# Attention phase of a four-layer graph network: the node mask moves from ScalarE to VectorE, and one VectorE multiply covers all products

**Profiler page.** One profiled execution on the slowest core, in us unless ns is written; L12 is line 12 of the kernel. 1 busy time (PEld: TensorE's weight loads), 2 busy tenths in 40 slices (PEclk: granted clock), 3 DMA queues, 4 the chain that ended last, 5 costly groups with the idle time before them and its releaser, 6 DMA issues. The chain is left out here.

```text
span 22363.1 us, 294022 instructions
## 1 busy us (share of the span) xinstructions
PE 16380.0 (73%) x71478; PEld 10824.2 (48%) x71478; DVE 15419.9 (69%) x29314; ACT 8252.3 (37%) x26230; POOL 14026.5 (63%) x12485
## 2 busy tenths in 40 slices
PE   3000047777776899999999999977888677777666
PEld 2000024444444566665555555555555555555555
DVE  4500476666664699999999999975555466664777
ACT  0000001111111477777777777754444322222111
POOL 0777735555662577778888887767777577773000
PEclk9999998888886899999999999989999899998666
DMA  3111123333333233333333333334555544443000
GB/s 150 51 52 52 35 63 98 98 98 98 98 98 72 80 96 96 96 96 95 96 96 96 96 96 96 96 81 136 144 145 143 129 114 115 114 114 82 9 9 10
DMA packets 1677628, 2038.35 MB, mean 91 GB/s; under 512 B 738646, under 2 KB 1178186, under 8 KB 1666966
## 3 DMA queue, kind: packets, MB, share of 16 engines
q0 software_dynamic: 550672, 962.87, 18.3%
q1 hardware_dynamic: 1106630, 999.26, 14.3%
q10 hardware_dynamic: 20160, 74.11, 0.8%
HBM read 1376.36 MB, written 658.69 MB: 91 GB/s over the span
## 5 line engine op out<-in xcount | busy, mean ns | idle before, releaser
L1678 POOL DMA_INDIRECT att_from_src<-table_src,att_records x1808 | 2430.3, 1344 | 723.0 <-issue 535.9
L1449 POOL DMA_INDIRECT rad_gathered<-table,rad_records x1808 | 1794.9, 993 | 1662.5 <-DMA rad_records<-records 1088.0
L1678 POOL DMA_INDIRECT att_from_dst<-table_dst,att_records x1808 | 2346.4, 1298 | 550.8 <-issue 548.7
L662 PE MATMUL lin_total<-lin_terms,lin_same_node 128*128 128x320 f32 x7232 | 2092.5, 446 | 423.2 <-issue 276.2
L778 PE MATMUL mes_total<-mes_terms,mes_same_node 128*128 128x272 f32 x7232 | 1871.8, 416 | 638.1 <-DVE mes_terms L742 636.7
L715 POOL DMA_INDIRECT mes_terms<-h,mes_records x1808 | 1908.3, 1055 | 610.6 <-issue 524.2
L605 POOL DMA_INDIRECT lin_gathered<-table,lin_records x1808 | 1908.6, 1056 | 603.4 <-issue 510.0
L375 POOL DMA_INDIRECT records<-bucket_records,bucket_place_i x1616 | 1717.3, 1063 | 685.9 <-issue 492.4
L778 PEld LDWEIGHTS mes_total<-mes_terms,mes_same_node 128*128 128x128 f32 x7232 | 1412.6, 200 | 1097.1 <-DVE mes_terms L742 626.5
L662 PEld LDWEIGHTS lin_total<-lin_terms,lin_same_node 128*128 128x128 f32 x7232 | 1379.3, 195 | 1136.2 <-issue 535.0
L647 ACT ACTIVATE lin_terms<-lin_gathered,lin_records 128x160 f32<-128x160 f32 x3616 | 1201.3, 414 | 1302.1 <-DMA lin_gathered<-table,lin_records 1249.5
(11 more groups left out here) (321 smaller groups left out, 42900.9 us busy)
## 6 DMA issues: line engine op xcount, KB each, us to landing
sums<-lin_sums SPq DMA_DIRECT2D x452, 320.0 KB
sums<-mes_sums SPq DMA_DIRECT2D x452, 272.0 KB
att_row<-features_ordered SPq DMA_DIRECT2D x452, 256.0 KB
sums<-rad_sums SPq DMA_DIRECT2D x452, 192.0 KB
features_ordered<-rad_turned SPq DMA_DIRECT2D x452, 166.0 KB
att_rbf<-features_ordered SPq DMA_DIRECT2D x452, 160.0 KB
rad_records<-records SPq DMA_DIRECT2D x452, 128.0 KB
att_records<-records SPq DMA_DIRECT2D x452, 128.0 KB
```

Of the source, the lines that this page charges most:

```text
L662: last = nc.tensor.matmul(total[b % 2][:, k, 0:HALF], eq[:, b % 2, g, :], terms[:, b % 2, g, 2 * k:2 * k + 2, :].rearrange("p k w -> p (k ...
L1449: pool.indirect_dma_start(out=rows_g[:, b, g, :], out_offset=None, in_=e.tab0[:, :], in_offset=bass.IndirectOffsetOnAxis(ap=rec[:, b, g, S ...
L1678: pool.indirect_dma_start(out=to[:, c, g, :], out_offset=None, in_=table[:, :], in_offset=bass.IndirectOffsetOnAxis(ap=rec[:, b, g, col:co ...
```

**Starting point.**

| what | value |
| --- | --- |
| time, median of 3 (lowest, highest) | 22366.96 us (22364.76, 22387.03) |
| time of the profiled execution | 22364.76 us |
| its span in the trace | 22363.1 us |
| mean granted clock of TensorE | 0.921 |
| busy over the span: PE, DVE, ACT, POOL | 73%, 69%, 37%, 63% |
| the mask's instructions: first and last start | 7496.7 us, 14918.0 us |

**Computes.**

```python
msg_s = (s_n @ Ws_src)[src] + (s_n @ Ws_dst)[dst]          # msg_v likewise, 3 components
w1 = rbf @ W_rbf
m1_s, m1_v = _cg_tp(msg_s, msg_v, y0, y1, w1[...], ...)    # products with edge_attr_4 = (y0, y1)
a = (m1_s @ W_alpha).reshape(e, H, AS_)
a = jnp.where(a > 0, a, 0.2 * a)
a = jnp.sum(a * alpha_dot, axis=-1, keepdims=True)
amax = jax.ops.segment_max(a, dst, num_segments=n)
ex = jnp.exp(a - amax[dst])
den = jax.ops.segment_sum(ex, dst, num_segments=n)
alpha = ex / (den[dst] + 1e-16)
val_s, val_v = ...                                          # sigmoid-gated linear maps of m1
m2_s, m2_v = _cg_tp(val_s, val_v, y0, y1, w2_ss, w2_sv, w2_vs, w2_vv0, w2_vv1)
h = ...                                                     # linear maps of m2, per head
agg = jax.ops.segment_sum(alpha * h, dst, num_segments=n)
```

**Patch.** The mask is made by DVE in one `is_equal` of the lane number and the edge's local number, at the head of the stage that adds the gathered rows; `apart` and its semaphore are gone, and so are the waits for the mask in the record load and ahead of PE's sums. `bring` copies columns 96 to 479 in one plain copy, without the y0 factor, and `scale` multiplies all 20 groups of 32 columns for each tile in one instruction. The edge record already holds y0 at the five positions that were skipped.

```diff
@@ semaphores and tiles
-        eq, apart = sb("same_node", [P, U, G, P]), sb("apart", [P, G, P])
+        eq = sb("same_node", [P, U, G, P])
@@ sync: load
                 after(sp, pp_done, U * i + (b - U + 1))
-                after(sp, cmp_done, U * i + (b - U + 1))
@@ vector: ends
+                dve.wait_ge(rec_loaded[b], 16 * (i + 1))
+                after(dve, sums_done, m - U + 1)
+                nc.vector.tensor_tensor(eq[:, b], spread(e.lane[:, :], 1, G), spread(rec[:, b, :, LOCAL], 2, P),
+                                        ALU.is_equal).then_inc(cmp_done, 1)
                 dve.wait_ge(gathered[c], 32 * G * (q + 1))
@@ vector: scale
-                nc.vector.tensor_tensor(zt[:, :, 0:3], zt[:, :, 0:3], spread(rec[:, b, :, BY:BY + 3], 3, V), ALU.mult)
-                nc.vector.tensor_tensor(zt[:, :, 8:], zt[:, :, 8:], spread(rec[:, b, :, BY + 8:BY + 20], 3, V), ALU.mult)\
+                nc.vector.tensor_tensor(zt, zt, spread(rec[:, b, :, BY:BY + 20], 3, V), ALU.mult)\
                     .then_inc(back_chain, 1)
@@ scalar: same, and its place at the end of the stages
-            def same(b, i):
-                ...
-                for g in range(G):
-                    last = nc.scalar.activation(apart[:, g, :], e.lane[:, :], ACT.Square,
-                                                bias=rec[:, b, g, LOCAL:LOCAL + 1], scale=-1.0)
-                ...
-                nc.scalar.activation(eq[:, b], apart[:, :, :], ACT.Relu, bias=1.0, scale=-FAR).then_inc(cmp_done, 1)
@@ scalar: bring
-                        nc.scalar.mul(to[:, 3 * V:8 * V], o[:, V:6 * V], rec[:, b, t, ATTR:ATTR + 1])
-                        nc.scalar.copy(to[:, 8 * V:3 * D], o[:, 6 * V:3 * D - 2 * V])
+                        nc.scalar.copy(to[:, 3 * V:3 * D], o[:, V:3 * D - 2 * V])
@@ tensor: sums
                 pe.wait_ge(pp_done, m + 1)
-                pe.wait_ge(cmp_done, m + 1)
```

More of the change, by code:

```diff
@@ L1612, in attention_phase @@
         rest_loaded, rest_sent = sem("rest_loaded"), sem("rest_sent")
-        (pool_passed, dve_passed, apart_done, cmp_done, other_done, eqT_done, msg_done, w1_done, f1_chain, m1_done, T_done, evac, al_done, vv_done,
+        (pool_passed, dve_passed, cmp_done, other_done, eqT_done, msg_done, w1_done, f1_chain, m1_done, T_done, evac, al_done, vv_done,
          gate_done, raw_done, lk_done, tv_done, vst_done, tg_done, vvt_done, spread_done, max_done, old_done, diff_done,
@@ L1616, in attention_phase @@
              sem(n) for n in (
-                 "pool_passed", "dve_passed", "apart_made", "compared", "other_made", "same_T_made", "msg_made", "w1_made", "front_chain", "m1_made",
+                 "pool_passed", "dve_passed", "compared", "other_made", "same_T_made", "msg_made", "w1_made", "front_chain", "m1_made",
                  "m1_turned", "m1_copied", "alpha_val_made", "vv_made", "gate_made", "raw_copied", "leaky_made", "tanh_made",
@@ L1846, in same_t @@
                 nc.scalar.activation(eq_t[:, c, :], other[:, c, :], ACT.Relu, bias=1.0, scale=-1.0).then_inc(eqT_done, 1)
-            def same(b, i):
-                m, c, q = U * i + b, b % 2, (U // 2) * i + b // 2
-                act.wait_ge(rec_loaded[b], 16 * (i + 1))
-                after(act, cmp_done, m)
-                for g in range(G):
-                    last = nc.scalar.activation(apart[:, g, :], e.lane[:, :], ACT.Square,
-                                                bias=rec[:, b, g, LOCAL:LOCAL + 1], scale=-1.0)
-                last.then_inc(apart_done, 1)
-                act.wait_ge(apart_done, m + 1)
-                after(act, sums_done, m - U + 1)
-                nc.scalar.activation(eq[:, b], apart[:, :, :], ACT.Relu, bias=1.0, scale=-FAR).then_inc(cmp_done, 1)
             def factor(b, i):
@@ L1908, in values @@
                 nc.scalar.activation(vst[:, c, :], tv[:, :], ACT.Copy, bias=1.0).then_inc(vst_done, 1)
-            pipeline(act, macros, (0, bring(range(G))), (1, values), (0, factor), (0, exps), (1, same_t), (1, same), depth=U)
+            pipeline(act, macros, (0, bring(range(G))), (1, values), (0, factor), (0, exps), (1, same_t), depth=U)
         @block.tensor
```

**Effect.** Run time went up by 1.2%.

The changed kernel takes 22644.49 us (median of 4 runs, 22622.0 to 22652.1) against 22371.07 us (22364.76 to 22387.03). That is 273 us slower. Over all 19 executions of the changed kernel (22622.0 to 22696.01 us) the ratio is 1.0125, with a 95% interval of 1.0112 to 1.0137. The profiled execution, 22696.01 us, is the slowest of the 19, so shares of its trace add up to more than the timed difference.

What follows compares the result with a forecast made beforehand. DVE replaces PE as the attention phase's bound: 0.41 us bare excess plus 0.14 us kept idle is 0.55 us a batch, times 452 is 250 us, 22367 + 250 = 22617 us; predicted 22615 us, range 22530 to 22770 us.

Steps and rivals of the forecast that it cites:

- PE bounds the phase before the change: Attention phase, batch of 16.46 us: PE busy 98.5%, DVE 95.3%; DVE idles 0.78 us, mostly 0.62 us waiting for PE's radial weights.
- The prices of VectorE's new work: On DVE per batch: mask compare of 512 elements 0.68 us; fused scaling of 2560 elements 2.82 us, 0.51 us more.
- VectorE's whole work: DVE's work per attention batch rises by 1.19 us, from 15.68 to 16.87 us.
- The slope of 1.04 ns an element: DVE's cost per added element, said to come from the 384-element (0.55 us) and 640-element (0.81 us) tensor_tensor.
- VectorE then stops waiting for PE and PE waits for VectorE: DVE no longer waits for radial weights (113.6 us over 182 batches); PE waits for weighted values, before in 26 batches only.
- the work taken from ScalarE is worth almost nothing: Taking the mask and one of two copies per tile from ACT gains almost nothing; it ends no long DVE wait.
- 0.14 us of idle would stay: DVE idle per batch not caused by PE (gathers at L1741, accumulator at L1734), kept on top of its work.
- The model as a whole: In the attention phase DVE's summed work becomes the bound: 0.55 us more a batch, 250 us over 452; chance of slower 0.94.

**Why the prediction's number was right and its account was not complete.**

The kernel got 273 us slower (22371.07 to 22644.49 us, ratio 1.0125), where 248 us were forecast. The main cause is the work that VectorE gained: one compare for the mask, and one multiply of 2560 elements in place of two of 384 and 1536. It costs in two ways, told apart by leaving out of both kernels the scatters that GpSimd makes on the side for the last layer. Without them a batch of the attention phase takes 16.822 us instead of 16.438 us, 0.384 us more, because VectorE becomes full (2993.83 us busy of 3000 us). The whole rise is 0.693 us by the traces and 0.60 us by the launch times (273 us over 452 batches). The other 0.22 to 0.31 us appear only with the scatters, because GpSimd becomes the engine that sets the period: a gather that starts during VectorE's long multiply of two SBUF operands ends 0.82 us behind it, and the change made that multiply 2.82 us long instead of 1.75 us.

**That PE bounds the phase before the change: right.** With 2.5 of 10.5 transfers a batch taken from GpSimd the old kernel's period moved only from 16.471 to 16.438 us, with PE 98.6% busy.

**The prices of VectorE's new work: right as durations, each a little off as additions.** The compare took 0.680 us (0.68 forecast), the fused multiply 2.818 us (2.82 forecast). But neighbouring VectorE instructions overlap by some 0.08 us. So the scaling, from its start to that of the next instruction, grew by 0.60 us (2.14 to 2.74 us) and not by 0.51 us, and the compare took 0.60 us of VectorE's time and not 0.68 us (with the scatters left out, 71 batches). VectorE's whole work was forecast at 16.87 us a batch; with the scatters left out it was 99.8% busy at a period of 16.82 us, which is 16.79 us. The slope of 1.04 ns an element is not that of the two instructions it was said to come from, (813 - 553) / 256 = 1.02 ns, but that between the 384-element and the 1536-element one; with 1.02 ns the multiply would have been forecast at 2.79 us.

**That VectorE then stops waiting for PE and PE waits for VectorE: right.** VectorE's wait for the radial weights fell from 113.6 us to 0.3 us in the stretch, and PE waits for the weighted values in all 175 batches instead of in 26 of 182. That the work taken from ScalarE is worth almost nothing fits the trace, where ScalarE's wait for PE's products grew from 282.7 to 759.3 us; no run took it away alone.

**That 0.14 us of idle would stay: wrong.** This is the term that failed. The idle was 3000 - 2942.37 = 57.6 us in 175 batches, 0.33 us, and 49.9 us of it is VectorE's wait for gathers, 0.285 us a batch against 0.08 us before. The prediction took that wait for a constant of the kernel. It never added up GpSimd's rows: 80% busy, plus 0.3 us ahead of each of the 1912 transfers, is the whole 3000 us. That the number came out only 25 us low is luck: GpSimd was no part of the reckoning, and its bound happened to lie only a third of a microsecond above VectorE's (17.164 against 16.822 us).

**The model as a whole: wrong for the parts.** By the sum of VectorE's work, either part alone would have fitted under PE's period or nearly so and cost 0 to 30 us. On the chip the fused scaling alone cost 229 us, 1.02% (1.0085 to 1.0119), with VectorE only 95.5% busy, and the mask alone 84 us, 0.37% (1.0023 to 1.0051). The multiply is the costly part; on top of it the compare adds about 0.2%.

How the multiply costs more than its own excess is shown by two runs on the fused scaling alone. Without the scatters its period fell from 17.043 to 16.702 us. With the scatters kept and the multiply cut in four of 640 elements, VectorE had more to do (2.94 us instead of 2.74 us at the scaling), and yet the period fell to 16.886 us and the loss from 229 to 140 us. Cut in four, it stretched gathers by 0.62 us a batch instead of 2.12 us, and GpSimd waited 1.7 us a batch. What was left, 0.264 us a batch without the scatters, is put down to a loop through PE and VectorE, by the waits: PE waited for VectorE in all 180 batches and VectorE for PE in 90, with VectorE 97.7% busy. That this loop grows with the scaling's length (0.184 us for 0.20 us, in two kernels that also differ in the scatters) is an inference.

The Trainium skill, SBUF — State Buffer, section Who interferes with whom, says that a VectorE instruction with two SBUF inputs contends with a GpSimd instruction that reads SBUF, and that the one that comes second waits. The trace agrees in kind: all 71 gathers that started during the fused multiply from 10000 to 11200 us ended 0.81 to 0.83 us after it (middle nine tenths), while none of 279 transfers that started during a VectorE operation with one operand in PSUM took over 1.01 us in the kernel before. The same section tells of a probe in which a `tensor_tensor` did not stall a DMA as a copy did; here a `tensor_tensor` stalls an indirect one, whose row numbers lie in SBUF, in every batch, and the measurement decides.

Left open: how the mask's cost alone (0.25 us a batch by the periods, 16.717 against 16.471 us, and 0.19 us by the launch times, 84 us over 452) divides between GpSimd, which is full in that kernel too, and the position of the compare ahead of the maxima. The mask alone with the scatters left out was not tried, nor was the changed kernel with its multiply cut in four. That a port lock is what holds the gather is not shown by itself either; shown are the gather's end behind the multiply's end, the operations that hold no gather, and what cutting the multiply does.

**What to carry to other kernels.**

Before adding work to an engine that looks free enough, add up every engine's busy time and its idle per instruction in that stretch: GpSimd at 80% busy was full, since 0.3 us ahead of each transfer is part of its cost. Full is not yet the bound, though: GpSimd was full before the change too, and relieving it gained 0.03 us a batch there and 0.34 us after the change. Where GpSimd issues gathers beside VectorE, merging elementwise operations with both operands in SBUF into one long one has a price beyond its elements; four shorter ones let a transfer in between here. And test the parts alone: a sum that fits the whole can be wrong in both of its terms.

**What the runs showed of the hardware.**

An indirect transfer of GpSimd takes 0.95 us, 1.25 us from start to start, when VectorE lets it. One that starts during a long VectorE operation on two SBUF operands ends 0.82 us behind that operation, for multiplies of 1.75 and 2.82 us and for an addition of 1.48 us; at the multiplies, from start to start it is then 11014.86 - 11012.23 = 2.63 us and 11012.94 - 11009.77 = 3.17 us. One that starts during a VectorE operation with one operand in PSUM is not held: 279 transfers, at most 1.01 us. The Trainium skill, Perfetto Trace Analysis, section GPSIMD Engine Instruction, advises to time GpSimd by start-to-start spacing and not by the reported spans; here both say the same, with 0.3 us between them.
